# Six adds per token tile in place of one reduction, half rounds by query half, and the root of the norms on ScalarE

## The diff under test

Three things change. The last two full-width rounds, both groups of heads of the last query chunk, become four half rounds, ordered by query half: half 0 of both groups, then half 1 of both. The routing of tiles 8 to 11 goes into the first two of them and that of tiles 12 and 13, with counts and slots too, into the last two; three more maxima go to ScalarE there; the scatters lose their pace by the exponentials and come in another order. The six gathered rows of a tile are added to `X` in six dependent VectorE instructions, each of which waits for its own gather alone. The scales of the second and third norm come from ScalarE's square root, then a reciprocal and three small VectorE instructions (one Newton step); `table_ahead` applies a function to one dummy number ahead of its use.

```diff
-        ROUNDS = [(c, g, None) for c in range(NC) for g in range(G)][:-1] + [(NC - 1, G - 1, 0), (NC - 1, G - 1, 1)]
+        ROUNDS = [(c, g, None) for c in range(NC - 1) for g in range(G)] + [(NC - 1, g, half) for half in range(2) for g in range(G)]
+        HALVES = 2 * (NC - 1)
...
+        LATE_RELUS = (18, 21, 25)
...
         def relu_on_act(u):
-            rnd, c, g, half, n, hp = pair_of(u)
-            return c >= 1 and g == 0 and place_of(u) in ACT_RELUS
+            return routing_place(u) in ACT_RELUS or late_place(u) in LATE_RELUS
...
# tensor: tiles 12 and 13 (s = 3) in the last two half rounds
-                if half == 1:
-                    if r == 4:
+                if late >= 0:
+                    if late == 4:
                         sums_turned(6, 7)
-                    if r == 11:
+                    if late == 11:
                         rows_turned(3, 7)
-                    if r == 14:
+                    if late == 14:
                         gates0(3, 7)
+                    if late == 22:
+                        counts0(3, 7)
...
             sums_turned(7, 0)
-            counts0(3, 7)
             rows_turned(4, 1)
...
# vector
+                    if late == 17:
+                        chunk_scores(3)
+                    if late == 20:
+                        chunk_choose(3)
+                    if late == 24:
+                        chunk_slots(3, 7)
-            chunk_scores(3)
...
-            chunk_choose(3)
             last_norm()
-            chunk_slots(3, 7)
...
# gpsimd
-            chunk_scatter(2, 0, 17, 3)
+            chunk_scatter(2, 0, 7, None)
             part_added(6)
-            chunk_scatter(2, 17, 19, 3)
+            chunk_scatter(2, 7, 9, None)
             chunk_norm(3)
+            chunk_scatter(2, 9, 16, None)
+            chunk_keys(3)
+            chunk_scatter(2, 16, 19, None)
+            chunk_counted(3)
             chunk_scatter(2, 19, 24, None)
-            chunk_keys(3)
+            chunk_scatter(3, 0, 8, None)
             chunk_power(4)
-            chunk_counted(3)
-            chunk_scatter(3, 0, 2 * TOP0, None)
+            chunk_scatter(3, 8, 2 * TOP0, None)
             chunk_scatter(4, 0, 2 * TOP0, None)
...
-            def chunk_scale(n, name, q):
-
-                t = slice(4 * q, 4 * q + 4)
-                pool.wait_ge(sem(name), q + 1)
-                gp.tensor_scalar(rstd[:, t], moments[:, t, 1], EPS, None, ALU.add).then_inc(sem("var_chunk"), 1)
-                pool.wait_ge(sem("var_chunk"), NS + n + 1)
-                gp.tensor_tensor(rstd[:, t], rstd[:, t], half[:, t], ALU.pow).then_inc(sem("rstd_chunk"), 1)
...
                 gathers(q, 0, TOP0)
-                if q >= 2:
-                    chunk_scale(TURN_OF_ROUTER[q - 2], "moments3", q - 2)
-                chunk_scale(TURN_OF_LOOKUP[q - 1], "moments2", q - 1)
                 gathers(q, TOP0, 4 * TOP0)
...
# scalar
+            def table_ahead(function):
+
+                A(epsc[:, next(table_turn):][:, :1], epsc[:, 0:1], function)
+
+            def deviation(name, q):
+
+                t = slice(4 * q, 4 * q + 4)
+                act.wait_ge(sem(name), q + 1)
+                A(rstd[:, t], moments[:, t, 1], ACT.Sqrt, bias=epsc[:, 0:1]).then_inc(sem("deviations"), 1)
...
+            table_ahead(ACT.Sqrt)
             for q in range(NC - 1):
+                if q >= 1:
+                    deviation("moments3", q - 1)
+                deviation("moments2", q)
+                table_ahead(ACT.Exp)
...
# vector
             def combined(q, i):
 
                 t = 4 * q + i
-                for g in range(IN_FLIGHT):
-                    dve.wait_ge(sem(f"gathered{g}"), 16 * (TOP0 // IN_FLIGHT) * (t + 1))
-                rows = GB[:, t, :, :]
-                step(TT(rows, rows, wtok[:, t, :].unsqueeze(2).to_broadcast([P, TOP0, P]), ALU.mult))
-                step(v.reduce_sum(routed[:, :], rows.rearrange("p k d -> p d k"), AX.X))
-                step(TT(X[:, t, :], X[:, t, :], routed[:, :], ALU.add))
+                for k in range(TOP0):
+                    g = TOP0 * t + k
+                    dve.wait_ge(sem(f"gathered{g % IN_FLIGHT}"), 16 * (g // IN_FLIGHT + 1))
+                    step(STT(X[:, t, :], GB[:, t, k, :], wtok[:, t, k:k + 1], X[:, t, :], ALU.mult, ALU.add))
                 step(v.bn_stats(stats[:, t, :], X[:, t, :]))
...
             def scaled(n, q, name):
 
-                dve.wait_ge(sem("rstd_chunk"), NC + NS + n + 1)
+                t = slice(4 * q, 4 * q + 4)
+                dve.wait_ge(sem("deviations"), n + 1)
+                step(v.reciprocal(rstd[:, t], rstd[:, t]))
+                step(STT(root_off[:, :], rstd[:, t], -0.5, rstd[:, t], ALU.mult, ALU.mult))
+                step(STT(root_off[:, :], moments[:, t, 1], EPS, root_off[:, :], ALU.add, ALU.mult))
+                step(STT(rstd[:, t], root_off[:, :], 1.5, rstd[:, t], ALU.add, ALU.mult))
```

More of the change, by code:

```diff
@@ L161, in build @@
         half = sb("half", [P, NT])
+        epsc = sb("epsc", [P, 2 + 10])
         gam = sb("gam", [P, 1])
@@ L292, in build @@
         rmax1 = sb("rmax1", [P, 4], f32, lk)
+        root_off = sb("root_off", [P, 4], f32, lk)
         passed = sb("passed", [P, E1, NT], f32, lk)
@@ L352, in build, with routing_place, late_place, sums_at @@
         ACT_RELUS = (14, 25, 27, 31)
+        LATE_RELUS = (18, 21, 25)
+        def routing_place(u):
+            rnd, c, g, half, n, hp = pair_of(u)
+            if c >= 1 and half is None and g == 0:
+                return place_of(u)
+            return u - ROUND_START[HALVES] if half == 0 else -1
+        def late_place(u):
+            return u - ROUND_START[HALVES + 2] if pair_of(u)[3] == 1 else -1
+        def sums_at(rnd):
+            c, g, half = ROUNDS[rnd]
+            return (6 + rnd % 2) * BANK if half is None else 6 * BANK + g * HALF
         def relu_on_act(u):
-            rnd, c, g, half, n, hp = pair_of(u)
-            return c >= 1 and g == 0 and place_of(u) in ACT_RELUS
+            return routing_place(u) in ACT_RELUS or late_place(u) in LATE_RELUS
         def relus(u, on_act):
@@ L632, in values @@
                 if n == 0 and hp == 0 and rnd >= 2:
-                    pe.wait_ge(sem("sums_taken"), rnd - 1)
-                    if g == 1:
+                    pe.wait_ge(sem("sums_taken"), rnd if rnd > HALVES else rnd - 1)
+                    if g == 1 and half is None:
                         pe.wait_ge(sem("counts0_out"), c)
@@ L637, in values @@
                 q = slice((u % 2) * HALF, (u % 2 + 1) * HALF)
-                part = hp if half is None else half
-                at = (6 + rnd % 2) * BANK + part * HALF
+                at = sums_at(rnd) + (hp * HALF if half is None else 0)
                 for j in range(HG):
@@ L652, in sums_turned @@
                 else:
-                    pe.wait_ge(sem("sums_taken"), p + 2)
+                    pe.wait_ge(sem("sums_taken"), HALVES + 2 * (p - 5))
                 for tt in range(2):
@@ L708, in _ @@
                     values(u - 2)
-                rnd, c, g, half, n, hp = pair_of(u)
-                r = place_of(u)
-                if c >= 1 and g == 0:
+                c, r, late = pair_of(u)[1], routing_place(u), late_place(u)
+                if r >= 0:
                     if r == 6:
@@ L1088, in sums_out @@
                 x = slice(0, CH) if half is None else slice(half * HALF, (half + 1) * HALF)
-                nc.scalar.copy(OT[g][:, x], bank(6 + rnd % 2)[:, x]).then_inc(sem("sums_taken"), 1)
+                nc.scalar.copy(OT[g][:, x], PS[:, sums_at(rnd):sums_at(rnd) + x.stop - x.start]).then_inc(sem("sums_taken"), 1)
             def rows_out(s, b):
@@ L1117, in _ @@
                       pair_banks(u).rearrange("p (k h q) -> p k h q", k=2, h=2), ACT.Exp).then_inc(sem("exp_done"), 1)
-                if rnd >= 1 and r == (4 if half is None else 2):
+                if rnd >= 1 and r == (4 if half is None else 2 if rnd == HALVES else 1):
                     sums_out(rnd - 1)
[L1120 to L1129, removed]
+                if routing_place(u) == 19:
+                    rows_out(c - 1, 7)
+                if routing_place(u) == 22:
+                    gates0_out(c - 1, 7)
+                if late_place(u) == 12:
+                    rows_out(3, 7)
+                if late_place(u) == 15:
+                    gates0_out(3, 7)
             sums_out(len(ROUNDS) - 1)
@@ L1179, in chunk_out @@
                 nc.scalar.copy(XT[:, q * CH:(q + 1) * CH], bank(b)).then_inc(sem("rows_out"), 1)
+            table_turn = iter(range(1, 12))
+            def table_ahead(function):
[4 more added lines that the diff above has]
+                A(rstd[:, t], moments[:, t, 1], ACT.Sqrt, bias=epsc[:, 0:1]).then_inc(sem("deviations"), 1)
             def router1_exp(q):
@@ L1212, in _ @@
                 lookup_out(q)
+                table_ahead(ACT.Sqrt)
+            deviation("moments2", NC - 1)
```

(21 more changed lines are left out.)

## The program it belongs to

```python
x = x + attn0(layernorm(x))        # 8 heads of 2 query and 16 value numbers, leaky scores, softmax over all 2048 keys
x = x + ffn0(layernorm(x))         # 64 experts, hidden size 96; six experts a token, and one shared expert
x = x + attn1(layernorm(x))        # looks numbers up in the first row by computed offsets, 4 points a head
x = x + ffn1(layernorm(x))         # 8 experts, hidden size 512; two experts a token

# ffn0
scores = sigmoid(x @ gate_w)
_, topk_idx = top_k(scores + gate_bias, 6)
topk_w = normalised(scores at topk_idx) * 2.5
routed = sum over the six experts e of token: topk_w[e] * (silu(x @ g[e]) * (x @ u[e])) @ d[e]

# layernorm
(x - mean) / sqrt(var + 1e-5)
```

## The kernel as it stood

| what | value |
|---|---|
| time, median of 3 runs | 886.85 us (885.42 to 889.4) |
| time of the profiled execution | 884.74 us |
| span of that execution | 882.9 us |
| TensorE busy | 700.3 us (79%) |
| VectorE busy | 639.9 us (72%) |
| ScalarE busy | 453.2 us (51%) |
| GpSimd busy | 439.8 us (50%) |
| chain that ended last | PE 55%, POOL 13%, DVE 10%, issue 7%, ACT 6%, DMA 6% |

### Its profile

The page is one execution under the profiler, slowest core; times in us unless marked ns, Lnnn a source line. Parts: engine busy times, 40 slices in busy tenths (PEclk is TensorE's granted clock), DMA queues, the critical chain, the costliest instruction groups (busy, mean ns, idle before and its releaser), DMA issues.

```text
span 882.9 us, 17482 instructions
## 1 busy us (share of the span) xinstructions
PE 700.3 (79%) x5989; PEld 409.0 (46%) x5989; DVE 639.9 (72%) x1333; ACT 453.2 (51%) x620; POOL 439.8 (50%) x674
## 2 busy tenths in 40 slices
PE   4799999999999999921999999715254684999991
PEld 2422223223322233311899998412223332899991
DVE  5899998999899999871677754558788873344442
ACT  4788887888888888700444444101011111455550
POOL 4140002352246216566777775777767655255552
PEclk9999999999999999955999999965555556999996
DMA  8999999999999501072887664111221111233336
GB/s 247 286 286 322 298 286 296 300 312 289 311 313 325 233 1 46 29 178 75 249 259 227 169 172 133 48 48 51 56 55 42 46 53 39 38 52 50 47 49 156
DMA packets 83479, 142.91 MB, mean 162 GB/s; under 512 B 10736, under 2 KB 75728, under 8 KB 81888
## 3 DMA queue, kind: packets, MB, share of 16 engines
q1 hardware_dynamic: 57744, 118.07, 45.2%
q0 software_dynamic: 12784, 17.40, 8.7%
q10 hardware_dynamic: 12864, 6.33, 2.6%
HBM read 116.57 MB, written 101.34 MB: 247 GB/s over the span
## 4 chain that ended last, share of the span: by engine, by line
PE 55%; POOL 13%; DVE 10%; issue 7%; ACT 6%; DMA 6%; SPq 2%; POOLq 0%; ACTq 0%; DVEq 0%
PE PS L641 14%; PE PS L977 8%; POOL GB L1384 8%; PE PS L626 8%; PE PS L615 7%; PE PS L987 4%; ACT PB L1113 3%; PE PS L779 3%; DMA XP<-slots_scratch 3%; PE PS L766 3%; PE PS L768 3%; POOL slots_scratch L1327 2%; PE PS L754 2%; ACT PS L1108 1%; DVE routed L1779 1%
## 5 line engine op out<-in xcount | busy, mean ns | idle before, releaser
L1625 DVE TENSOR_SCALAR PS<-PS 128x1024 f32<-128x1024 f32 x244 | 289.6, 1228 | 13.6 <-PE PS L615 9.4
L1113 ACT ACTIVATE PB<-PS 128x1024 f32<-128x1024 f32 x224 | 228.1, 1026 | 46.1 <-PE PS L626 39.6
L641 PE MATMUL PS<-PB,VS 128*32 128x256 f32 x2048 | 163.8, 392 | 0.1
L1327 POOL DMA_INDIRECT slots_scratch<-XN,slot x96 | 92.8, 966 | 52.8 <-ACT PB L1113 29.3
L1384 POOL DMA_INDIRECT GB<-y_scratch,slotc x96 | 94.9, 988 | 36.6 <-issue 29.0
L615 PE MATMUL PS<-QS,KP 64*128 64x512 bf16 (+1 forms) x576 | 98.9, 359 | 9.1 <-ACT PB L1113 6.1
L626 PE MATMUL PS<-QM,KP 64*128 64x512 bf16 (+1 forms) x576 | 100.3, 363 | 2.0 <-DVE PS L1625 1.7
L1429 POOL DMA_INDIRECT sums_scratch<-YO,XG x39 | 60.7, 1556 | 60.3 <-DVE YO L1993 59.0
L977 PE MATMUL PS<-XTT,WB 128*128 128x128 f32 x624 | 77.8, 279 | 0.1
L977 PEld LDWEIGHTS PS<-XTT,WB 128*128 128x128 f32 x624 | 74.3, 196 | 0.8 <-issue 0.6
L626 PEld LDWEIGHTS PS<-QM,KP 64*128 64x128 bf16 x576 | 25.1, 93 | 103.5 <-issue 50.0
(11 more groups left out here) (291 smaller groups left out, 1317.1 us busy)
## 6 DMA issues: line engine op xcount, KB each, us to landing
y_scratch<-YP SPq DMA_DIRECT2D x80, 128.0 KB, 2.4
slots_scratch<-slots_scratch SPq DMA_DIRECT2D x1, 8768.0 KB, 34.1
W0GU<-in_w0gu SPq DMA_DIRECT2D x1, 6144.0 KB, 49.2
XP<-slots_scratch ACTq DMA_DIRECT2D x80, 64.0 KB, 2.7
XP<-slots_scratch SPq DMA_DIRECT2D x80, 64.0 KB, 2.6
W1GU<-in_w1gu SPq DMA_DIRECT2D x8, 512.0 KB, 4.0
W0D<-in_w0d SPq DMA_DIRECT2D x1, 3072.0 KB, 17.0
XG<-slots_scratch SPq DMA_DIRECT2D x39, 68.5 KB, 2.0
```

The lines of the kernel that those rows point to most:

```text
L641: last = mm(PS[32 * j:32 * j + 32, at:at + HALF], VS[:, n, g * HG + j, :], PB[u // 2 % 3][:, 2 * (j % 2) + j // 2, q], start=(n == 0 and h ...
L1113: A(PB[u // 2 % 3][:, 2 * hp:2 * hp + 2, :], pair_banks(u).rearrange("p (j q) -> p j q", j=2), ACT.Exp).then_inc(sem("exp_done"), 1)
L1327: gp.indirect_dma_start(slots0_dram.rearrange("b p d -> (b p) d"), bass.IndirectOffsetOnAxis(ap=slot0[:, t, k:k + 1], axis=0), XN[:, t, 0: ...
L1625: TS_(pair_banks(u), pair_banks(u), 4.0, 0.0, ALU.mult, ALU.max).then_inc(sem("relu_done"), 1)
```

## A guess before measuring

GpSimd's scatters bound the end of attention; VectorE and GpSimd hold each other up in the gather stretch. 7.5 us and about 10.5 us make 18 us off 886.85: about 869 us, between 860 and 878.

## Timing with the edit

New time over old: 0.9838, so faster.

The changed kernel took 872.78 us (median of 4 runs, 869.63 to 875.04) beside 887.45 us for the kernel before: 0.9838 of its time, 95% interval 0.9802 to 0.9873, or 14.7 us less. The profiled execution has a span of 870.0 us against 882.9.

What follows compares the result with a forecast made beforehand.

Steps and rivals of the forecast that it cites:

- The end of attention: GpSimd's scatters set the end; routing tiles 12 and 13 inside the last 32 units takes 7.5 us off.
- The longer attention: In attention, more routing between the units lengthens it by about 2 us.
- 3 us of idle time: At the end of attention, GpSimd idles some 3 us awaiting the slots of tiles 14 and 15.
- Each tile's combination: Gather stretch: 2.8 us becomes 2.3 us with six dependent adds, 0.8 us gained, twelve times, about 9.8 us.
- The first chunk: Gather stretch: only the last add follows the gather, 2.2 us; first scale waits about 1.4 us, not 3.69, counted as 2.3.
- The scales: Gather stretch: four small dependent steps per scale, about 0.9 us, eight times, against shorter old waits: about 3 us back.
- Another 1 us: Gather stretch: 1 us lost where the adds stood in the shade of TensorE.
- The sum for this half: Gather stretch: 9.8 + 2.2 + 2.3 - 4, about 10.5 us off.
- The table loads: On ScalarE: the loads should hide in its idle time.
- The strongest way to the other side: Unpaced scatters, added routing and bank waits stall attention, table switches land before norms: about 893 us; slower had 0.03.

## Afterwards

### Why the prediction was right, and where its terms were off

Forecast were 869 us, 18 us less, with 860 to 878 as the range; measured were 872.78 us, 14.7 us less, and 871.04 us in a second set. The mechanism was right and its sizes were in part lucky. The main cause of the gain lies in the second half of the kernel, the gather stretch from GpSimd's first gather to its last dispatch of the second router, which fell from 194.8 to 184.1 us. VectorE's own sequence, not GpSimd's queue, sets the pace there, and six dependent adds that follow the gathers are shorter than a multiply, a reduction and an add that wait for all six. With the six adds alone the kernel before fell from 886.44 to 879.59 us. The second cause is the early routing of tiles 12 and 13: with the attention part alone the kernel before fell to 882.11 us. Term by term:

- **The end of attention: forecast 7.5 us, measured 4.3 us by time, 5.0 us in the trace.** The mechanism was right: twelve scatters, 15 us of GpSimd's queue, now run before the slots of the last two tiles are there. The longer attention was right too: the last exponential ended at 373.3 us and ends at 375.2, forecast 2 us (over all traces 374.1 and 375.6 us on average). The terms that the forecast names (15.1 us, less 3 us of idle time and 2 us of attention) leave 10 us and not 7.5; but 7.5 us is about what its times give, if the slots of the last two tiles come 8 us after 378.40 and 2 us later with the attention, at 388.4 us. They came at 390.3 us. The step from the normalisation to the slots took 8 us (382.3 to 390.3 us), as forecast. The mis-sized term is the start of that normalisation, 3.9 us later than before: 2 us for the longer attention, which the sum had, and 2 us in which its power stands behind scatters in GpSimd's queue, which the sum left out. With the power put two scatters earlier the last scatter started at 403.0 us in place of 405.15, 7.1 us before the 410.15 of the kernel before.
- **Each tile's combination: forecast 0.8 us, measured 0.5 us.** The forecast's own figures, 2.8 us for the old sequence and 2.3 us for the new one, differ by 0.5 us and not by 0.8, and 12 times 0.8 is 9.6 and not 9.8. Both figures were too small by about 0.3 us: the old sequence takes 3.13 us from its start to the next step (0.96 + 1.45 + 0.29 + 0.29 us already make 3.0), the new one 2.64 us. In it the adds take 0.38 us each, not 0.33 us. An instruction of the same kind and shape with a constant as its scalar took 0.29 us, and these adds, with a weight for each partition, take 0.35 us. Twelve tiles make 5.9 us in place of 9.8, and this is the term that was most off.
- **The first chunk: forecast 2.2 and 2.3 us, measured 5.3 us together.** The first normalisation came 39.7 us after the first gather, and comes 34.4 us after it with adds and root changed. What the sum did not say is that the two gains hang together: with the adds alone 0.3 us was left of theirs, since VectorE then waited 5.8 us for a power that stood behind six gathers, where it had waited 3.7 us. The single waits count mostly here: with all six gathers awaited before the first add, the changed kernel's first normalisation came 1.9 us later and its gather stretch was 3.3 us longer (187.3 us).
- **The scales: forecast about 3 us lost to the small steps in the later chunks, measured about 1 us.** From the first normalisation to the last dispatch it took 155.1 us before and 156.0 us with the root alone moved; with the adds it took 148.6 us without the root moved and 149.8 us with it. By time the kernel with the root alone did not differ from the one before (886.71 beside 886.44 us). It freed 11.7 us in GpSimd's queue, and VectorE's 8.6 us of waiting for powers became 0.7 us of waiting for roots, against eight sets of small steps at 0.8 us. Leaving three of the four small steps out made the gather stretch 3.5 to 4.2 us shorter in the trace, so they do lie on the path; by time that could not be seen.
- **Another 1 us was taken off where the adds would stand in the shade of TensorE; none was lost.** With the adds alone VectorE's waits for TensorE behind the first normalisation were 19.3 us in place of 19.2, and this part became 6.5 us shorter, no less than the 5.9 us of twelve tiles.
- **The sum for this half came out by luck.** 9.8 + 2.2 + 2.3 - 4 is 10.3 us, forecast as 10.5, and the trace has 10.7 us. The errors cancel: 4 us too much for the tiles, against 1 us too little for the first chunk and 3 us too much taken off for the scales and the shade.
- **The table loads hide, as forecast.** ScalarE's timeline in the changed kernel at the first norm:

```profile
582.64 0.30 ACT L1207 ACTIVATE rstd<-moments,epsc 128x4 f32<-128x4 f32 x1 [12.08 <-DVE moments L1815]
582.96 1.28 ACT L1201 ACT_TABLE_LOAD   x1
584.25 0.20 ACT L1201 ACTIVATE epsc<-epsc 128x1 f32<-128x1 f32 x1
586.18 0.59 ACT L1195 COPY XT<-PS 128x512 f32<-128x512 f32 x1 [1.72 <-PE PS L851]
```

Ten such loads were added, 12.8 us in all, and one that stood at 594.6 us fell away (13 loads in the kernel in place of 4). VectorE waited for ScalarE's root only 0.7 us in total. The load back to the exponential's table runs while VectorE scales and TensorE transposes, and ScalarE still idles 1.72 us before its next copy, and 1.16 us or more at the other four places. The Trainium skill ("ScalarE: Activation LUTs", "What ACT_TABLE_LOAD costs") gives 1283 ns for the load, which the trace agrees with (1.28 us), and about 2.66 us for a whole switch. The dummy activation here starts 0.01 us after the load, so the longer figure is not seen in this case.

The strongest way to the other side, stalls in attention by unpaced scatters and by the shared bank, did not come: attention became 1.5 to 2 us longer in all, with the added routing in it.

What stays open: how much of the earlier start the expert stage takes. Between the last scatter and the first gather the traces show 141.8 to 144.0 us with the old attention part (four traces, average 142.7) and 141.5 to 145.6 us with the new one (nine traces, average 143.7); a difference of 1 us is smaller than either spread. Open too is what each piece of the attention part brings: the half rounds with the early routing, the scatters without a pace and the three maxima moved to ScalarE were only run together.

### What to carry to other kernels

Before taking work off a queue, ask who waits for whom over the whole stretch: 11.7 us freed in GpSimd's queue were by themselves worth nothing by time, while 0.5 us a tile on VectorE and the waits for single gathers alone brought 6.9 us.

Finishing data early pays only if the next step's small operand is not produced by an in-order queue that is busy with long work. The first normalisation came 0.3 us earlier with the adds alone, 2.5 us with the root alone and 5.3 us with both. So put such a small step where its input becomes ready: GpSimd's power for the last two tiles, put two scatters earlier, moved the last scatter by 2.1 us.

When a sum of small gains is made, take each instruction's cost from one with the same kind of operands, from start to next start, and work the sum out again: here a gain of 0.8 us was written for a difference of 0.5 us.

### What the runs showed of the hardware

The same VectorE operation on the same 128x128 shape took 0.29 us with a constant as its scalar and 0.35 us (median of 96) with a value for each partition. Here are both in the changed kernel (the operation, its minimum, median and maximum in ns, and the first and last start in us):

```profile
L1850 DVE SCALAR_TENSOR_TENSOR ix<-ix x4: 291/291/291, 591.8 to 696.0; 128x128 f32<-128x128 f32 x4
```

```profile
L1809 DVE SCALAR_TENSOR_TENSOR X<-GB,wtok,X x96: 317/352/415, 559.8 to 684.2; 128x128 f32<-128x128 f32 x96
```

Two things differ between them, the scalar and the tiles that are read, so the scalar as the cause is argued, not shown. A second group with a value for each partition (L1897, which reads TensorE's result tile) also took 0.35 us, median of 16. On GpSimd a scatter or gather of one tile kept the engine 0.94 to 0.96 us in most cases and the next started 1.25 to 1.26 us after its start, and a power over four columns took 1.04 us; on ScalarE the root over the same four columns took 0.30 us, and each dependent step over four columns on VectorE followed 0.2 us after the one before (583.25, 583.45, 583.65 and 583.85 us in the changed kernel).
